# Moving the down-weight stores of a dequantization pipeline onto one queue, with four output buffers

## The chip, the cores and the metric

The kernel runs on the eight cores of one Trainium2 chip. Each core takes one of eight sequences of 4096 tokens, and the cores do not talk to each other: each dequantizes all weights for itself. The metric is device time in microseconds of the slowest core.

Engines are called TensorE (matrix products), VectorE, ScalarE, GpSimd and SP (in the profile PE, DVE, ACT, POOL, SP). SP computes nothing; it issues transfers. ScalarE and GpSimd issue transfers too, from the same instruction stream that holds their computing.

## The reference, cut to what matters

One layer, width 2048. A layer norm feeds attention (16 heads of 128, latent keys and values of 64, causal) and, beside it, a gated feed-forward block of inner width 5632 whose weights are packed four-bit numbers with a scale for every 128 inputs:

```python
xn = _layernorm(x, axis=-1)
x = x + _L0_attn_ref(xn, wq, wk_lat, wv_lat, k_expand, v_expand, proj_w) \
      + _L0_ffn_ref(xn, gate_up_packed, gate_up_scales, down_packed, down_scales)

# _L0_ffn_ref
w_gu = _dequant_fp4(gate_up_packed, gate_up_scales, GROUP_SIZE)
w_down = _dequant_fp4(down_packed, down_scales, GROUP_SIZE)
gate_up = jnp.einsum('bsh,oh->bso', x, w_gu)
gate, up = (gate_up[..., :I], gate_up[..., I:])
h = jax.nn.silu(gate) * up
y = jnp.einsum('bsi,hi->bsh', h, w_down)
rms = jnp.sqrt(jnp.mean(y * y, axis=-1, keepdims=True) + EPS)
return y / rms
```

## The kernel before

Each engine has one list of instructions, filled in the order in which the Python code records them, and works through it in that order. A transfer is an instruction in the list of the engine that issues it. Waits on semaphores stand in front of the instruction that needs them, so an engine that waits for a transfer's source to be ready does nothing else in the meantime.

There are four stages with a barrier between them.

1. Layer norm, transposes, the q projection with its rotation, and the latent keys and values, in 8 slabs of 512 tokens. In a slab each of 16 q blocks (dc) loads its weights wqb on SP's queue, multiplies (L591), is copied by ScalarE (L598), and rotated (L558 to L567, recorded one block later).
2. Attention, head by head, in 8 query tiles (qt) of 512. A tile runs over its key blocks of 128: scores (L799), exponentials on ScalarE (L804 to L817), row sums (L828) and the product with the values (L830). At its end come Ln and Exp of the row sums on ScalarE (L845, L847), a broadcast of the result by TensorE (L850), a copy of it to rbcs (L853) and the scaling of the output (L855), both on VectorE. The broadcast lands in the first of two score buffers, so the next tile's first scores wait for rbcs.
3. The output projection.
4. The down projection of the feed-forward block, with the weights wdn read from wdn_s.

Two kinds of work are pumped into stages 1 to 3, that is, recorded a few units at a time between the instructions of the stage. An f0 unit (mk_f0_unit) dequantizes 128 x 1024 weights: six operations on VectorE (L375 to L389), two on GpSimd (L392, and L395, which writes the buffer f0wo), then the store of the result to DRAM. There are 264 units: 176 for the gate and up weights, each with one store on GpSimd's queue, then 88 for the down weights, each with eight stores of 128 x 128, alternately on SP and ScalarE (L402 to L407 of the code; the profile gives them all the line of the helper, L176). A slab of stage 1 pumps 2 units in each of its four token blocks and 1 in each q block, 24 in all; then each query tile pumps 3 until none is left. GpSimd issues the loads of packed weights two units ahead.

An f1 unit (mk_f1_unit) is one block of 128 gate and 128 up columns over 1024 tokens: 32 gate matmuls and 32 up matmuls (L683), Silu on ScalarE (L691), the product with up on VectorE (hb, L694) and two stores of hb on SP. Its weights guw come in eight loads on SP, recorded one unit ahead. From stage 2 on, f1 units are pumped: one at the head's start, one at the end of each query tile.

At the end of a query tile the order in the code is: scores and sums, three f0 units with all their stores, one f1 unit with the loads of the next one's weights ahead of it, then Ln, Exp, the broadcast, rbcs and the scaling. So in heads 0 to 2 ScalarE's list holds the f0 stores ahead of Silu, Ln and Exp; SP's list holds f0 stores, then guw loads, then hb stores; and VectorE's list holds 18 f0 operations ahead of hb and rbcs. In the last slab of stage 1, SP's list alternates between stores of a unit and the load of the next wqb.

f0wo has two buffers. Before GpSimd writes one, the stores of the unit two earlier must have landed.

Of the kernel before, what the change touches and what calls it, by code (L numbers as in the profile page):

```python
# [9 lines left out]
BF16 = mybir.dt.bfloat16  # L10
# [234 lines left out]
def build_program(cfg, dbg=False, upto=9, f2n=9):  # L245
# [44 lines left out]
    with stack:  # L290
        P = Prog(nc, stack)

        def mksb(st_, name, shape, dt):
            return st_.enter_context(nc.sbuf_tensor(name, shape, dt))
# [33 lines left out]
        OSL = 1024  # L328
        f0s = contextlib.ExitStack()
# [5 lines left out]
            f0t[nm] = (mksb(f0s, "f0" + nm, [128, OSL], dt), Buf("f0" + nm))  # L335
        f0byt = [(mksb(f0s, f"f0byt{i}", [128, OSL], U16), Buf(f"f0byt{i}")) for i in range(2)]
        f0sm = [(mksb(f0s, f"f0sm{i}", [128, OSL], F16), Buf(f"f0sm{i}")) for i in range(2)]
        f0wo = [(mksb(f0s, f"f0wo{i}", [128, OSL], BF16), Buf(f"f0wo{i}")) for i in range(2)]

        f0_units = []  # L340

        def mk_f0_unit(bytes_d, scales_d, w_out_d, wB, ncols, bc, sl, hi, ui):
            c0 = sl * OSL
            n = min(ncols, c0 + OSL) - c0
            byt, bB = f0byt[(ui // 2) % 2]
            smt, sB = f0sm[(ui // 2) % 2]
            sh = 2 if hi else 6
            msk = 0x80 if hi else 0x8
            sgs = -0.015625 if hi else -0.25
            ab = "b" if (ui % 2) else "a"  # L350
            d1, b1 = f0t["d1"]
            d2, b2 = f0t["d2" + ab]
            d3, b3 = f0t["d3" + ab]
            d4, b4 = f0t["d4"]
            d5, b5 = f0t["d5" + ab]
            p1, pb1 = f0t["p1" + ab]
            p2, pb2 = f0t["p2"]
            wo, woB = f0wo[ui % 2]

            def load():  # L360
                if not hi:
                    P.dma("pool", byt[:, 0:n], bytes_d[bc * 128:(bc + 1) * 128, c0:c0 + n], bB)
                    P.dma("pool", smt[0:64, 0:n],
                          scales_d[2 * bc:2 * bc + 1, c0:c0 + n].broadcast_to((64, n)), sB)
                    P.dma("pool", smt[64:128, 0:n],
                          scales_d[2 * bc + 1:2 * bc + 2, c0:c0 + n].broadcast_to((64, n)),
                          sB, fresh=False)

            def work():
                orow = bc * 128 + hi * ((C if w_out_d is wgu_sd else I) // 2)  # L370
                nh = n // 2
                mask32 = 0x01C001C0
                msk32 = (msk << 16) | msk
                sgsh = 12 if msk == 0x8 else 8
                P.op("dve", lambda e, nh=nh: e.tensor_scalar(  # L375
                    d1[:, 0:n].bitcast(I32), byt[:, 0:n].bitcast(I32), sh, mask32,
                    ALU.logical_shift_left, ALU.bitwise_and), rd=[bB], wr=[b1])
                P.op("dve", lambda e: e.tensor_scalar(  # L378
                    d2[:, 0:n], d1[:, 0:n], 0x3F00, None, ALU.add), rd=[b1], wr=[b2])
                P.op("dve", lambda e: e.tensor_scalar(  # L380
                    d3[:, 0:n], d2[:, 0:n].bitcast(BF16), 2.0, 1.0,
                    ALU.mult, ALU.subtract), rd=[b2], wr=[b3])
                P.op("dve", lambda e, msk32=msk32: e.tensor_scalar(
                    d4[:, 0:n].bitcast(I32), byt[:, 0:n].bitcast(I32), msk32, None,
                    ALU.bitwise_and), rd=[bB], wr=[b4])
                P.op("dve", lambda e, sgsh=sgsh: e.tensor_scalar(
                    d5[:, 0:n].bitcast(I32), d4[:, 0:n].bitcast(I32), sgsh, 0x3F803F80,
                    ALU.logical_shift_left, ALU.bitwise_or), rd=[b4], wr=[b5])
                P.op("dve", lambda e: e.tensor_tensor(  # L389
                    p1[:, 0:n], d2[:, 0:n].bitcast(BF16), d3[:, 0:n], ALU.min),  # L390
                    rd=[b2, b3], wr=[pb1])
                P.op("pool", lambda e: e.tensor_tensor(  # L392
                    p2[:, 0:n], p1[:, 0:n], d5[:, 0:n], ALU.mult),
                    rd=[pb1, b5], wr=[pb2])
                P.op("pool", lambda e: e.tensor_tensor(  # L395
                    wo[:, 0:n], p2[:, 0:n], smt[:, 0:n], ALU.mult),
                    rd=[pb2, sB], wr=[woB])
                if w_out_d is wgu_sd:
                    P.store("pool", w_out_d[orow:orow + 128, c0:c0 + n], wo[:, 0:n],
                            woB, wB)  # L400
                else:
                    cch = orow // 128  # L402
                    for j in range(n // 128):
                        P.store("sp" if j % 2 == 0 else "act",
                                w_out_d[(c0 // 128 + j) * 128:(c0 // 128 + j + 1) * 128,
                                        cch * 128:(cch + 1) * 128],
                                wo[:, j * 128:(j + 1) * 128], woB, wB)  # L407
            return load, work

        ui = 0  # L410
        n_gate_units = [0]
        for (bytes_d, scales_d, w_out_d, wB, ncols, nbc) in (
                (gub_d, gus_d, wgu_sd, dB["wgu"], 2 * I, cfg.NBC_GU),
                (dnb_d, dns_d, wdn_sd, dB["wdn"], C, cfg.NBC_DN)):
            nsl = (ncols + OSL - 1) // OSL
            for bc in range(nbc):
                for sl in range(nsl):
                    for hi in (0, 1):
                        f0_units.append(mk_f0_unit(bytes_d, scales_d, w_out_d, wB,
                                                   ncols, bc, sl, hi, ui))  # L420
                        ui += 1
            if w_out_d is wgu_sd:
                n_gate_units[0] = ui
# [688 lines left out]
```

How the kernel before makes its waits and increments, by code:

```python
            def f(e):  # L221
                seen = {}
                for wts, fn, ev, inc in recs:
                    byname = {}
                    for (sem, val) in wts:
                        k = id(sem)
                        if byname.get(k, (None, -1))[1] < val:
                            byname[k] = (sem, val)
                    for k, (sem, val) in byname.items():
                        if seen.get(k, -1) >= val:
                            continue
                        e.wait_ge(sem, val)
                        seen[k] = val
                    if fn is None:
                        continue
                    inst = fn(e)
                    if inc:
                        inst.then_inc(ev[0], inc)
```

## Time and profile before

| what | us |
|---|---|
| median of 5 runs | 10970.56 |
| lowest and highest of them | 10266.64, 11257.54 |
| the profiled execution, its own time | 10316.02 |
| its span, from the first to the last instruction, slowest core | 10314.5 |
| the same for the other cores | 10211.2 to 10283.2 |
| busy of that span: TensorE, VectorE, ScalarE, GpSimd | 7740.0, 2663.9, 2632.6, 1490.2 |

Rows of the profile name the line of the kernel, the engine, the operation and the tiles, as out<-in. Times are in microseconds from the start of the span, durations of single instructions in a tile's view in nanoseconds. In square brackets stands how long the engine was idle before, and what ended that; "issue" there means that the profile shows nothing that the engine waited for. ACTq and SPq are the queues on which ScalarE and SP issue transfers; a transfer's issue is not counted as busy time. PEld is TensorE's loading of weights.

### The profile page before, as it was taken

The page shows a single profiled execution, that of the slowest core. Times are in us where ns is not written, and L with a number is a line of the kernel's source. Part 1 is how long each engine was busy: PE and PEld are TensorE (multiplying, and loading weights), DVE is VectorE, ACT ScalarE, POOL GpSimd, SP SyncE. Part 2 cuts the span into 40 slices and gives each one's busy share as a digit, 9 for nine tenths or more (in the row PEclk, how much of TensorE's full clock was granted, in tenths as well). Part 3 has the DMA queues.
Part 4 walks back from the last instruction along what each step waited for, and adds up shares of the span by engine and source line. Part 5 has one row for each costly group of instructions (what it writes and reads, how often), then busy time and mean ns, then how long its engine had stood idle before and what let it go on. Part 6 is the DMA issues. An engine that isn't in the chain of part 4 may idle for free.

```text
span 10314.5 us, 98238 instructions; the slowest of 8 cores (10211.2 to 10314.5 us)
## 1 busy us (share of the span) xinstructions
PE 7740.0 (75%) x29821; PEld 2849.0 (28%) x30408; DVE 2663.9 (26%) x4704; ACT 2632.6 (26%) x4179; POOL 1490.2 (14%) x1104
## 2 busy tenths in 40 slices
PE   3445445666668888888888888888588768998985
PEld 1112111122222222222222222222233323333432
DVE  5888884333330111101111011110100110111111
ACT  1111110333234444444444444444000000000000
POOL 5677663322320000000000000000000000000000
PEclk8777767878789989999999998989799989978987
DMA  7445444222321121111121112121333333324332
GB/s 198 145 143 152 146 134 117 64 61 56 71 54 41 44 62 43 44 41 44 47 63 39 41 44 49 44 56 41 115 102 102 110 122 117 124 94 144 131 110 86
DMA packets 1106883, 888.52 MB, mean 86 GB/s; under 512 B 876115, under 2 KB 1005140, under 8 KB 1082452
## 3 DMA queue, kind: packets, MB, share of 16 engines
q1 hardware_dynamic: 960020, 570.69, 20.4%
q10 hardware_dynamic: 109056, 196.13, 6.0%
q0 software_dynamic: 37312, 115.38, 3.8%
q8 instruction: 276, 4.52, 0.2%
q14 instruction: 219, 1.79, 0.1%
HBM read 640.79 MB, written 241.17 MB: 86 GB/s over the span
## 4 chain that ended last, share of the span: by engine, by line
PE 59%; DVE 16%; issue 9%; ACT 6%; DMA 6%; POOL 2%; SPq 1%; ACTq 1%; DVEq 1%; POOLq 0%
PE yd L1045 12%; PE gp L683 11%; PE up L683 10%; PE smp L828 6%; PE yps L830 5%; PE ap L904 5%; PE sp L799 4%; ACT pt L817 3%; DVE f0d2b L378 2%; PE qp L591 2%; DVE f0d3b L380 1%; DMA ht<-h_s 1%; SPq L176 1%; DVE f0d2a L378 1%; DMA ysl<-y_s 1%
## 5 line engine op out<-in xcount | busy, mean ns | idle before, releaser
L817 ACT ACTIVATE pt<-sp,nbias 128x512 bf16<-128x512 f32 x1792 | 1217.5, 686 | 1096.2 <-PE sp L799 1058.4
L1045 PE MATMUL yd<-ht,dnw 128*128 128x512 bf16 x5511 | 1346.3, 406 | 67.6 <-DMA dnw<-wdn_s 35.0
L683 PE MATMUL gp<-xfq,guw 128*128 128x512 bf16 x5499 | 1303.8, 395 | 20.0 <-DMA guw<-wgu_s 8.3
L683 PE MATMUL up<-xfq,guw 128*128 128x512 bf16 x5499 | 1237.1, 379 | 7.0
L828 PE MATMUL smp<-pt,onesb 128*1 128x512 bf16 (+3 forms) x2304 | 886.1, 385 | 363.6 <-DVE pt L808 108.6
L799 PE MATMUL sp<-qh,ktb 128*128 128x512 bf16 (+3 forms) x2224 | 854.0, 394 | 127.5 <-DVE rbcs L853 120.5
L694 DVE TENSOR_TENSOR hb<-sil,up 128x1024 bf16<-128x1024 bf16 x176 | 215.0, 1222 | 2675.9 <-PE up L683 2436.2
L830 PE MATMUL yps<-pt,vtb 128*128 128x512 bf16 (+3 forms) x2272 | 901.2, 397 | 0.0
L1045 PEld LDWEIGHTS yd<-ht,dnw 128*128 128x128 bf16 x5632 | 570.4, 103 | 814.7 <-issue 361.7
L683 PEld LDWEIGHTS gp<-xfq,guw 128*128 128x128 bf16 x5632 | 564.3, 101 | 699.0 <-issue 111.2
L591 PE MATMUL qp<-xnT,wqb 128*128 128x512 bf16 x2008 | 577.5, 451 | 222.3 <-DMA wqb<-wqb_s 134.2
L904 PE MATMUL ap<-pwb,ysl 128*128 128x512 bf16 x2008 | 479.2, 399 | 344.7 <-DMA ysl<-y_s 263.1
L683 PEld LDWEIGHTS up<-xfq,guw 128*128 128x128 bf16 x5632 | 551.2, 98 | 664.4
L691 ACT ACT_TABLE_LOAD x145 | 186.0, 1283 | 1956.2 <-PE gp L683 1400.8
L808 DVE TENSOR_TENSOR pt<-pd,tri 128x128 bf16<-128x128 bf16 x512 | 115.5, 226 | 2200.1 <-ACT pd L804 1615.0
L1059 ACT ACTIVATE y<-ybf 128x512 bf16<-128x512 bf16 x128 | 80.6, 629 | 2014.9 <-DVE ybf L1056 2014.9
L395 POOL TENSOR_TENSOR f0wo<-f0p,f0sm 128x1024 bf16<-128x1024 bf16 x264 | 579.7, 2196 | 64.6 <-POOL f0p L392 62.7
L828 PEld LDWEIGHTS smp<-pt,onesb 128*1 128x1 bf16 x2304 | 182.5, 79 | 1418.5 <-issue 1418.5
L537 PE MATMUL trp<-ident,xnm 128*128 128x128 bf16 x512 | 115.6, 267 | 489.7 <-DVE xnT L541 264.2
L850 PE MATMUL sp<-rsum,onesf 1*128 1x512 f32 x256 | 165.5, 730 | 322.0 <-ACT rsum L847 322.0
L392 POOL TENSOR_TENSOR f0p<-f0p1a,f0d5a 128x1024 bf16<-128x1024 bf16 x132 | 284.2, 2153 | 772.7 <-DVE f0p1a L389 768.2
L830 PEld LDWEIGHTS yps<-pt,vtb 128*128 128x128 bf16 x2304 | 222.1, 96 | 590.5 <-issue 559.4
(92 smaller groups left out, 5702.0 us busy)
## 6 DMA issues: line engine op xcount, KB each, us to landing
guw<-wgu_s SPq DMA_DIRECT2D x1408, 128.0 KB, 2.9
dnw<-wdn_s ACTq DMA_DIRECT2D x64, 1408.0 KB, 7.5
wqb<-wqb_s SPq DMA_DIRECT2D x112, 512.0 KB, 5.2
wgu_s<-f0wo POOLq DMA_DIRECT2D x176, 256.0 KB, 2.9
h_s<-hb SPq DMA_DIRECT2D x352, 128.0 KB, 1.8
ht<-h_s SPq DMA_DIRECT2D x8, 5632.0 KB, 25.9
xts<-x SPq DMA_DIRECT2D x32, 1024.0 KB, 7.7
xq<-x ACTq DMA_DIRECT2D x64, 512.0 KB, 6.7
```

The source lines that it names most:

```text
L378: P.op("dve", lambda e: e.tensor_scalar(d2[:, 0:n], d1[:, 0:n], 0x3F00, None, ALU.add), rd=[b1], wr=[b2])
L392: P.op("pool", lambda e: e.tensor_tensor(p2[:, 0:n], p1[:, 0:n], d5[:, 0:n], ALU.mult), rd=[pb1, b5], wr=[pb2])
L395: P.op("pool", lambda e: e.tensor_tensor(wo[:, 0:n], p2[:, 0:n], smt[:, 0:n], ALU.mult), rd=[pb2, sB], wr=[woB])
L591: last = e.matmul(qps[dp][:, j * QW:(j + 1) * QW], wqb_s[dp][:, cc * 128:(cc + 1) * 128], xnT_s[p][:, cc * SLAB + j * QW: cc * SLAB + (j + ...
L683: last = e.matmul(tgt[:, m * MW:(m + 1) * MW], guw_s[op_][:, cc * 256 + col: cc * 256 + col + 128], xf_s[:, cc * TQ + m * MW: cc * TQ + (m ...
L694: P.op("dve", lambda e, jp=jp: e.tensor_tensor(hb_s[jp][:], sil_s[:], ups[:], ALU.mult), rd=[silB, upsB], wr=[hbB[jp]])
L799: P.op("pe", lambda e, sp_=sp_, kc=kc, qt=qt, q0=q0, hp=hp: e.matmul(sps[sp_][:, q0:QT], ktb_s[:, kc * 128:(kc + 1) * 128], qh_s[hp][:, qt ...
L817: P.op("act", lambda e, sp_=sp_, pp=pp: e.activation(pt_s[pp][:], sps[sp_][:], AF.Exp, bias=cs["nbias"][:, 0:1], scale=SCALE), rd=[spsB[sp ...
L828: e.matmul(smp[:, q0:QT], cs["onesb"][:], pt_s[pp][:, q0:QT], start=(kc == 0), stop=(kc == kmax - 1))
L830: return e.matmul(yps[:, q0:QT], vtb_s[:, kc * 128:(kc + 1) * 128], pt_s[pp][:, q0:QT], start=(kc == 0), stop=(kc == kmax - 1))
L904: last = e.matmul(aps[ccs // 2][:, (ccs % 2) * 512:(ccs % 2) * 512 + 512], ysl_s[:, hd * 512 + jb * 128: hd * 512 + jb * 128 + 128], pwb_s ...
L1045: last = e.matmul(yds[tti][:, m * DW:(m + 1) * DW], dnw_s[ccp][:, ic * 128:(ic + 1) * 128], ht_s[tti][:, ic * TT + m * DW:(ic) * TT + (m + ...
```

## The change

The buffer f0wo gets four copies instead of two, and unit ui uses copy ui % 4. All eight stores of a down unit are issued by SP, where before every second one was issued by ScalarE. Nothing else differs.

```diff
-        f0wo = [(mksb(f0s, f"f0wo{i}", [128, OSL], BF16), Buf(f"f0wo{i}")) for i in range(2)]
+        f0wo = [(mksb(f0s, f"f0wo{i}", [128, OSL], BF16), Buf(f"f0wo{i}")) for i in range(4)]
...
-            wo, woB = f0wo[ui % 2]
+            wo, woB = f0wo[ui % 4]
...
                     for j in range(n // 128):
-                        P.store("sp" if j % 2 == 0 else "act",
+                        P.store("sp",
                                 w_out_d[(c0 // 128 + j) * 128:(c0 // 128 + j + 1) * 128,
                                         cch * 128:(cch + 1) * 128],
                                 wo[:, j * 128:(j + 1) * 128], woB, wB)
```

## Rows read from the trace of the kernel before

**Rows 1.** The waits: engine, line, releaser, total us, times, longest us.

```profile
ACT L691 <- issue: 555.4, 24, 25.6
PE sp L850 <- ACT rsum L847: 322.0, 24, 16.0
```

**Rows 2.** Tile view of f0wo, SP's stores: duration ns min/median/max, first and last.

```profile
L176 SPq DMA_DIRECT2D wdn_s<-f0wo x352: 319/432/1449, 1557.0 to 3061.4; - x176
```

**Rows 3.** Timeline, fourth query tile of head 0: start us, us, engine, what.

```profile
1928.54 7.07 PE L683 MATMUL gp<-xfq,guw 128*128 128x512 bf16 x31
...
1935.44 7.07 PE L683 MATMUL up<-xfq,guw 128*128 128x512 bf16 x32
...
1935.84 14.85 ACTq L176 DMA_DIRECT2D wdn_s<-f0wo  x12
...
1943.42 0.68 DVE L389 TENSOR_TENSOR f0p1b<-f0d2b,f0d3b 128x1024 bf16<-128x1024 bf16 x1
...
1946.63 2.12 POOL L395 TENSOR_TENSOR f0wo<-f0p,f0sm 128x1024 bf16<-128x1024 bf16 x1 [0.20 <-POOL f0p L392]
...
1950.76 4.91 SPq L176 DMA_DIRECT2D guw<-wgu_s  x8
1950.78 1.28 ACT L691 ACT_TABLE_LOAD   x1 [23.00 <-issue]
...
1953.34 1.22 DVE L694 TENSOR_TENSOR hb<-sil,up 128x1024 bf16<-128x1024 bf16 x1 [9.23 <-ACT sil L691]
...
1955.97 2.04 PE L850 MATMUL sp<-rsum,onesf 1*128 1x512 f32 x2 [13.46 <-ACT rsum L847]
1958.12 0.69 DVE L853 COPY rbcs<-sp 128x512 f32<-128x512 f32 x1 [3.56 <-PE sp L850]
...
1958.96 1.01 PE L799 MATMUL sp<-qh,ktb 128*128 128x512 bf16 x2 [0.94 <-DVE rbcs L853]
```

**Rows 4.** Timeline, the end of a query tile of head 3, TensorE.

```profile
3241.03 6.85 PE L683 MATMUL gp<-xfq,guw 128*128 128x512 bf16 x31
...
3254.72 1.12 PE L850 MATMUL sp<-rsum,onesf 1*128 1x512 f32 x2
...
3256.94 0.59 PE L799 MATMUL sp<-qh,ktb 128*128 128x512 bf16 x2 [1.09 <-DVE rbcs L853]
```

**Rows 5.** Chain of waits: first gate matmuls of heads 0, 3, 4 (start, us, what).

```profile
1771.62 9.62 PE gp L683 x31
...
3091.47 8.48 PE gp L683 x31
...
3412.37 8.46 PE gp L683 x31
```

**Rows 6.** Views of lines L564 and L561, VectorE: duration ns min/median/max.

```profile
L564 DVE TENSOR_TENSOR rs<-rop,sqb x128: 677/684/693, 119.9 to 1719.6; 128x512 bf16<-128x512 f32 x128
...
L561 DVE TENSOR_TENSOR rs<-qsc,cqb x128: 415/418/2221, 119.6 to 1717.5; 128x512 bf16<-128x512 bf16 x128
```

**Rows 7.** Transfers: queue, count, KB each, median us from issue to landing.

```profile
guw<-wgu_s SPq DMA_DIRECT2D x1408, 128.0 KB, 2.9
...
wdn_s<-f0wo SPq DMA_DIRECT2D x352, 32.0 KB, 1.6
```

**Rows 8.** Timeline, second query tile of head 0, TensorE: first scores, first gate matmuls.

```profile
1824.86 1.01 PE L799 MATMUL sp<-qh,ktb 128*128 128x512 bf16 x2 [0.94 <-DVE rbcs L853]
...
1835.45 7.07 PE L683 MATMUL gp<-xfq,guw 128*128 128x512 bf16 x32
```

**Rows 9.** Timeline, last slab of stage 1, one turn of SP and TensorE.

```profile
1586.92 1.75 SPq L176 DMA_DIRECT2D wdn_s<-f0wo  x4
...
1588.82 0.33 SPq L176 DMA_DIRECT2D wqb<-wqb_s  x1
...
1594.71 3.61 PE L591 MATMUL qp<-xnT,wqb 128*128 128x512 bf16 x16 [3.21 <-DMA wqb<-wqb_s]
...
1608.47 1.75 SPq L176 DMA_DIRECT2D wdn_s<-f0wo  x4
```

## The prediction, made before the changed kernel was run

> **What bounds the kernel now.** I read the profile in this order: the waits, to see which engine stands idle for what; the tile view of f0wo, because that is the buffer the change touches; the timeline of one query tile in which units are pumped; the same stretch of a later head, where none is left; and the last slab of the first stage.
>
> The first waits to see are two that come exactly 24 times [rows 1]: ScalarE idle 555.4 us before L691 (the Silu that closes a gate/up unit), and TensorE idle 322.0 us before L850, waiting for ScalarE's rsum. 24 is the number of query tiles in heads 0 to 2. Of the 264 units the first stage pumps 8 x 24 = 192, and the other 72 go out three to a query tile. All 72 are down units (gate units end at 176), so each has four stores on ScalarE's queue.
>
> The tile's timeline shows how the two waits hang together [rows 3]. The gate matmuls start at 1928.54 and the up matmuls end at 1935.44 + 7.07 = 1942.51. ScalarE's twelve stores run from 1935.84 to 1950.69: GpSimd ends the third unit at 1946.63 + 2.12 = 1948.75 and the last stores follow. Only then, at 1950.78, does ScalarE load the table for Silu; then come Silu, Ln, Exp, the broadcast on TensorE at 1955.97, rbcs at 1958.12 and the next tile's scores at 1958.96. The table load's idle time is put down to "issue", but it ends where the stores end: the gate result had been there since about 1935.6. TensorE stood still from 1942.51 to 1955.97. From the gate to the next scores this tile takes 1958.96 - 1928.54 = 30.42 us.
>
> In head 3, with no unit left, the same stretch takes 3256.94 - 3241.03 = 15.91 us, and the broadcast follows the up matmuls without a gap [rows 4]. So in heads 0 to 2 the bound is not TensorE, but ScalarE waiting in its own queue for GpSimd.
>
> **The change part by part.** *ScalarE's 352 stores go.* The 72 x 4 = 288 of heads 0 to 2 free the stretch above. What is late next? ScalarE can start its table load when the gate matmuls end. In head 3 its whole chain is ready by the end of the up matmuls, so the broadcast could start at 1942.51. VectorE is next: its 18 operations for the three units stand ahead of hb and rbcs in program order, and the last ends at 1943.42 + 0.68 = 1944.10 [rows 3], 15.56 us after the gate began. Behind it come hb (1.22 us), rbcs (0.69 us) and the gaps as they are now (0.08, 0.08 and 0.15 us): 15.56 + 1.22 + 0.69 + 0.31 = 17.78 us. Before it was 30.42, so a tile gains 12.64 us, and 24 tiles gain 303 us.
>
> Bounds of this term: if the VectorE work cost nothing, the stretch would be head 3's 15.91 us, a gain of 24 x 14.51 = 348 us. A second way to the upper bound: heads 0 to 2 take 3091.47 - 1771.62 = 1319.85 us, head 3 takes 320.90 [rows 5]; 1319.85 - 3 x 320.90 = 357 us. At the low end, GpSimd still works until 1948.75, beside hb and rbcs. If these had to wait for it, a tile would lose 1948.75 - 1944.10 = 4.65 us of its gain, 112 us in all. The nearest row is L564, which like hb and ytb reads one operand from PSUM: its 128 runs took 677 to 693 ns. L561, in the same loop of the first stage but with both operands in SBUF, went from 415 to 2221 ns, so GpSimd was there to hold it up [rows 6]. hb, rbcs and ytb are of the first kind, so I take no loss and keep 112 us for the range.
>
> *SP gets those stores.* It issues them at a median of 432 ns [rows 2]. In heads 0 to 2 that is 12 more a tile, but two thirds of them lie in SP's wait for GpSimd. Behind the third unit stand 8 instead of 4 stores, and behind these the eight loads of the next gate/up weights (guw) and the two h stores. Counted from the gate's start: GpSimd ends at +20.2, eight stores at 0.432 us end at +23.7, the eight loads (4.91 us) at +28.6 [rows 3], and the last lands 2.9 us later [rows 7], at +31.5. They are wanted by the next tile's gate, at 17.8 us plus that tile's scores. The shortest such tile is the second of a head, with scores for 1835.45 - 1824.86 = 10.59 us [rows 8]: wanted at +28.4, so the gate is 3.1 us late. The up matmuls then end at 13.97 + 3.1 = 17.1 us, hb and rbcs follow, and the stretch ends at about 19.3 instead of 17.8: 1.5 us, once a head, 5 us in all. The third tile has half as many scores again and covers it. The first tile of a head has a gate/up unit of its own ahead of it, without stores, and covers it too. Bounds: nothing, or 3.1 us in all 24 tiles, 74 us.
>
> *The last slab of the first stage.* There 16 down units go out, one after each q block, and SP carries the loads of wqb behind the stores. The chain is visible [rows 9]: stores at 1586.92, the wqb load at 1588.82, the q matmuls that waited for it at 1594.71, then the rope, a unit on VectorE and GpSimd, and the stores at 1608.47. One turn spans two units and passes one group of four stores of 1.75 us on SP. With eight in the group a turn is 1.75 us longer: 8 turns, 14 us lost. ScalarE's own stores are not on this chain, so their removal gives nothing here. Bounds: nothing, or 28 us if every unit pays.
>
> *Four f0wo buffers instead of two.* GpSimd's write now waits for the stores of four units ago rather than two. In the tile shown, the third unit is written from 1946.63, while the first unit's stores were free to go from 1935.8 [rows 3], and there are only eight of them, 3.5 us of issue. So the wait is already covered by the middle unit, and also with all the stores on SP. I cost it at nothing; a store queue about 7 us later would end that cover.
>
> The Trainium skill, "DMA: Bandwidth & Descriptors", section "Issuing engines are not separate DMA queues", says that starting transfers from several engines saves only the time the sequencers need to issue them, which is usually small beside the transfer. By that rule alone this change would shift issue time from one queue to another and the sum would be close to nothing. The rule is silent on what stands behind a store that waits, and that is what the rows show here.
>
> **Sum.** -303 + 5 + 14 = -284 us. The profiled execution took 10316.0 us, of which 10314.5 are span; less 284 gives 10032, and I say 10030 us. That execution lies at the fast end of the five runs shown (10267 to 11258, median 10971): the forecast is for an execution of that kind.
>
> **Rivals.** *A: GpSimd still holds VectorE.* hb and rbcs wait for the third unit's end. The gain is 303 - 112 = 191 us, the time about 10316 - 191 + 19 = 10144. For it: VectorE's unit operations do stretch beside GpSimd, as L561 does. Against it: L564's 677 to 693 ns [rows 6].
>
> *B: only issue time moves.* Something else that I don't see also waits for GpSimd's end, so the Silu chain starts at 1948.75 instead of 1950.78. Then 24 x 2.03 = 49 us are gained and 19 lost: about 10286, no change. This is what the rule of that page would come to. For it: there is an "issue" in the wait's row, which names no releaser [rows 1]. Against it: the ScalarE stores end 0.09 us before the table load, and no operand of Silu, Ln or Exp comes from GpSimd.
>
> *C: SP becomes the bound, slower.* If 24 stores on one queue landed one after the other at their issue-to-landing time of 1.6 us [rows 7], they would take 38 us from +7.3, and eight loads at 2.9 us another 23: the next gate not before +69. A head now takes 1319.85 / 3 = 440 us, 55 a tile with its preamble; eight tiles of 69 are 552 us, at least 112 more a head, 336 in all: about 10650. It decides against the change once the weights come later than some 55 us after the previous gate. Against it: SP already issues eight loads of 128 KB in 4.91 us, so transfers of one queue overlap, and a store has a quarter of those bytes.
>
> **How the numbers follow.** Main case 0.79, A 0.08, B 0.07, C 0.06. The main case's own range is 9955 (357 us) to 10090 (the full 28 us in the slab and about 50 us of the late weights). To leave out no more than 2 in 10 the range goes up to A: 9955 to 10145. Over 2%, about what a measurement of this kernel can tell from no change, is 206 us: the main case is faster, A and B are within 2%, C is slower. Hence 0.79, 0.15, 0.06.
>
> **What would show it.** Right: ScalarE's wait before L691 put down to the gate matmuls in all tiles, TensorE's 322 us before L850 gone; gate to next scores near 17.8 us in heads 0 to 2 with rbcs behind VectorE's unit work; heads of about 440 - 101 = 339 us; the last slab some 14 us longer, with TensorE waiting for wqb. Wrong: hb or rbcs longer than 1.22 and 0.69 us, or starting with GpSimd's end (A); the broadcast still behind GpSimd (B); gate matmuls waiting for guw in most tiles (C).

## The result, and the profile after

The changed kernel is faster: its time is 0.9703 of the time before, 95% interval 0.9558 to 0.9848. The interval lies below 1 but reaches above 0.98, so it does not settle whether the gain is more than 2%, as the main case had it. Its profiled execution took 9990.5 us, with a span of 9988.9, where before it was 10316.0 and 10314.5. The median of its six runs is 10386.6 us (9987.8 to 11014.1) against 10992.3 for ten runs of before; these medians mix in executions in which one die had a low TensorE clock, and the ratio leaves such executions out.

The first thing to read is the list of waits of the changed kernel (engine, line, releaser, total us, times, longest us):

```profile
ACT L691 <- PE gp L683: 1618.7, 145, 151.7
...
PE qp L591 <- DMA wqb<-wqb_s: 150.9, 27, 13.6
...
PE gp L683 <- DMA guw<-wgu_s: 29.4, 5, 10.8
```

Both waits of [rows 1] are gone. All 145 waits of ScalarE before L691 are now put down to the gate matmuls. A small new wait has come up: of the five gate blocks that wait for guw (two before, 8.3 us in all), three are the second tiles of heads 0 to 2, with waits of 5.35, 4.60 and 4.80 us. The longest, 10.8 us, stands at the first gate of head 0, where the kernel before waited 7.07.

Next, the tile that [rows 3] showed, the fourth of head 0, in the changed kernel (timeline: start us, us, engine, what):

```profile
1904.00 7.07 PE L683 MATMUL gp<-xfq,guw 128*128 128x512 bf16 x32
1904.08 0.43 DVE L378 TENSOR_SCALAR f0d2b<-f0d 128x1024 uint16<-128x1024 uint16 x1
...
1906.78 2.12 POOL L392 TENSOR_TENSOR f0p<-f0p1b,f0d5b 128x1024 bf16<-128x1024 bf16 x1 [18.17 <-DVE f0p1b L389]
1907.02 2.17 DVE L378 TENSOR_SCALAR f0d2a<-f0d 128x1024 uint16<-128x1024 uint16 x1
...
1911.15 1.28 ACT L691 ACT_TABLE_LOAD   x1 [7.91 <-PE gp L683]
1911.30 16.60 SPq L176 DMA_DIRECT2D wdn_s<-f0wo  x24
...
1917.90 1.12 PE L850 MATMUL sp<-rsum,onesf 1*128 1x512 f32 x2
1918.88 0.68 DVE L389 TENSOR_TENSOR f0p1b<-f0d2b,f0d3b 128x1024 bf16<-128x1024 bf16 x1
1919.48 1.21 DVE L694 TENSOR_TENSOR hb<-sil,up 128x1024 bf16<-128x1024 bf16 x1
...
1920.61 0.68 DVE L853 COPY rbcs<-sp 128x512 f32<-128x512 f32 x1
...
1921.44 1.01 PE L799 MATMUL sp<-qh,ktb 128*128 128x512 bf16 x2 [2.42 <-DVE rbcs L853]
1922.09 2.12 POOL L395 TENSOR_TENSOR f0wo<-f0p,f0sm 128x1024 bf16<-128x1024 bf16 x1 [0.20 <-POOL f0p L392]
...
1928.05 4.96 SPq L176 DMA_DIRECT2D guw<-wgu_s  x8
```

The table load for Silu comes as soon as the gate matmuls end, the broadcast follows the up matmuls, and then rbcs waits behind VectorE's last unit operation and hb. From the gate to the next scores it is 1921.44 - 1904.00 = 17.44 us, where it was 30.42. GpSimd writes the third unit after the next tile's scores have begun, and of the queues shown only SP's stores still stand behind it.

How the change is spread over the kernel is seen in a view by stretches. The first is of the kernel before (core 0), the second of the changed one (core 5), each the slowest core of its execution; the columns are the stretch, its length, busy time of TensorE, its weight loads, VectorE, ScalarE and GpSimd, then the granted TensorE clock, the share of the transfer engines and GB/s. The stretches are: up to the first gate matmul; heads 0 to 2; from there to the last broadcast of attention; to the first matmul of the last stage; the last stage.

```profile
0.00:1771.00 1771.00, 812.54 (x2944) 328.88 (x2992) 1330.47 (x2096) 223.84 (x505) 1124.32 (x858) 0.74 0.51 150
1771.00:3091.00 1320.00, 879.59 (x3129) 279.58 (x3192) 468.85 (x698) 428.94 (x657) 365.87 (x246) 0.80 0.26 61
3091.00:7250.00 4159.00, 3624.00 (x13519) 1188.39 (x13792) 479.81 (x1124) 1853.85 (x2839) 0.00 (x0) 0.92 0.19 46
7250.00:8551.00 1301.00, 919.72 (x4016) 406.73 (x4096) 135.50 (x115) 34.02 (x33) 0.00 (x0) 0.87 0.40 117
8551.00:10314.00 1763.00, 1504.15 (x6215) 645.40 (x6336) 249.23 (x672) 91.97 (x145) 0.00 (x0) 0.86 0.33 112
```

```profile
0.00:1784.00 1784.00, 817.38 (x2992) 327.66 (x2992) 1342.12 (x2096) 224.42 (x505) 1131.15 (x858) 0.74 0.51 149
1784.00:2797.00 1013.00, 856.92 (x3190) 275.19 (x3190) 464.88 (x696) 429.14 (x657) 365.98 (x246) 0.90 0.32 78
2797.00:6957.00 4160.00, 3654.79 (x13793) 1187.58 (x13794) 480.52 (x1126) 1855.59 (x2839) 0.00 (x0) 0.91 0.19 47
6957.00:8265.00 1308.00, 928.05 (x4098) 407.66 (x4097) 135.56 (x115) 34.05 (x33) 0.00 (x0) 0.87 0.39 116
8265.00:9988.00 1723.00, 1468.84 (x6336) 635.46 (x6336) 248.79 (x672) 91.97 (x145) 0.00 (x0) 0.89 0.35 115
```

Heads 0 to 2 became 307 us shorter, and the two middle stretches are within 7 us. The first stage is 13 us longer and the last 40 us shorter, but these are two different cores. Core by core, heads 0 to 2 are 301 to 307 us shorter on all eight, 1316.8 us before and 1013.6 after by the median of the cores. The first stage ends at 1756 to 1792 us before and at 1768 to 1785 after, on core 5 at 1784.6 in both. The last stage, of which no instruction was changed, takes 1675 to 1763 us before, at a granted clock of 0.91 to 0.86, and 1668 to 1724 after. So the change's own work is about 303 us in heads 0 to 2, less what it costs in the first stage; the 40 us of the last stage are none of it.

What the change cost in the first stage lies in its last slab, where SP's stores stand ahead of the loads of wqb. The first and last q blocks of that slab on core 5, before and then after:

```profile
1557.82 5.55 PE L591 MATMUL qp<-xnT,wqb 128*128 128x512 bf16 x16 [0.48 <-DVE xnT L541]
...
1726.14 5.03 PE L591 MATMUL qp<-xnT,wqb 128*128 128x512 bf16 x16 [8.45 <-DMA wqb<-wqb_s]
```

```profile
1544.57 5.58 PE L591 MATMUL qp<-xnT,wqb 128*128 128x512 bf16 x16 [0.48 <-DVE xnT L541]
...
1724.64 5.99 PE L591 MATMUL qp<-xnT,wqb 128*128 128x512 bf16 x16 [11.92 <-DMA wqb<-wqb_s]
```

From the first to the last block it is 168.3 us before and 180.1 us after on this core: 11.8 us lost. From the start of the first block to the end of the last, the eight cores take 165.5 to 175.6 us before and 181.8 to 187.7 after; the loss on a core is 8.7 to 17.0 us, with a median of 14.7.

### The profile page after: what moved, and what is told of

Its sections match the earlier page's. It is cut to its first block, busy times and chain, and to the rows that moved or that the text cites. A ratio compares the mean times of both kernels' runs of the same rounds, so it can differ in the third digit from the quotient of the medians.

```text
span 9988.9 us, 98743 instructions; the slowest of 8 cores (9904.1 to 9988.9 us)
## 1 busy us (share of the span) xinstructions
PE 7726.0 (77%) x30408; PEld 2833.6 (28%) x30408; DVE 2671.9 (27%) x4704; ACT 2635.2 (26%) x4179; POOL 1497.1 (15%) x1104
## 4 chain that ended last, share of the span: by engine, by line
PE 62%; DVE 16%; issue 8%; DMA 6%; ACT 5%; SPq 2%; POOL 1%; DVEq 1%; ACTq 0%; POOLq 0%
PE yd L1045 13%; PE gp L683 12%; PE up L683 11%; PE smp L828 6%; PE yps L830 6%; PE ap L904 5%; PE sp L799 4%; ACT pt L817 3%; PE qp L591 2%; DVE f0d2b L378 2%; SPq L176 2%; DVE f0d3b L380 1%; DMA ht<-h_s 1%; DVE f0d2a L378 1%; DVE hb L694 1%
## 5 line engine op out<-in xcount | busy, mean ns | idle before, releaser
L1045 PE MATMUL yd<-ht,dnw 128*128 128x512 bf16 x5632 | 1313.3, 395 | 54.1 <-DMA dnw<-wdn_s 34.7
L799 PE MATMUL sp<-qh,ktb 128*128 128x512 bf16 (+3 forms) x2304 | 881.4, 392 | 144.0 <-DVE rbcs L853 144.0
L591 PE MATMUL qp<-xnT,wqb 128*128 128x512 bf16 x2048 | 583.8, 450 | 225.4 <-DMA wqb<-wqb_s 150.9
L395 POOL TENSOR_TENSOR f0wo<-f0p,f0sm 128x1024 bf16<-128x1024 bf16 x264 | 586.1, 2220 | 62.9 <-POOL f0p L392 62.6
L392 POOL TENSOR_TENSOR f0p<-f0p1a,f0d5a 128x1024 bf16<-128x1024 bf16 x132 | 284.6, 2156 | 678.6 <-DVE f0p1a L389 673.4
L591 PEld LDWEIGHTS qp<-xnT,wqb 128*128 128x128 bf16 x2048 | 226.5, 112 | 560.6 <-issue 413.7
```

The lines of the kernel that those rows point to most:

```text
L392: P.op("pool", lambda e: e.tensor_tensor(p2[:, 0:n], p1[:, 0:n], d5[:, 0:n], ALU.mult), rd=[pb1, b5], wr=[pb2])
L395: P.op("pool", lambda e: e.tensor_tensor(wo[:, 0:n], p2[:, 0:n], smt[:, 0:n], ALU.mult), rd=[pb2, sB], wr=[woB])
L591: last = e.matmul(qps[dp][:, j * QW:(j + 1) * QW], wqb_s[dp][:, cc * 128:(cc + 1) * 128], xnT_s[p][:, cc * SLAB + j * QW: cc * SLAB + (j + ...
L799: P.op("pe", lambda e, sp_=sp_, kc=kc, qt=qt, q0=q0, hp=hp: e.matmul(sps[sp_][:, q0:QT], ktb_s[:, kc * 128:(kc + 1) * 128], qh_s[hp][:, qt ...
L1045: last = e.matmul(yds[tti][:, m * DW:(m + 1) * DW], dnw_s[ccp][:, ic * 128:(ic + 1) * 128], ht_s[tti][:, ic * TT + m * DW:(ic) * TT + (m + ...
```

## The experiments

The theory: ScalarE's stores waited for GpSimd in ScalarE's own list, ahead of Silu, Ln and Exp, and with them gone VectorE's unit operations set the stretch. The rivals: the two more buffers did it; only issue time moved, whichever queue has the stores; GpSimd or SP is what sets the stretch now. "Heads 0 to 2" is always the time from the first gate matmul of head 0 to that of head 3, "the q loop" the time from the first to the last q block of the last slab, both read from a core whose granted clock was as in the profiles above.

**Four buffers, stores as before.** The edit against the kernel before:

```diff
-  ... for i in range(2)]          # f0wo
+  ... for i in range(4)]
-            wo, woB = f0wo[ui % 2]
+            wo, woB = f0wo[ui % 4]
```

> Only the four f0wo buffers; the stores alternate between SP and ScalarE as before. Theory (the time is lost because ScalarE's stores wait for GpSimd ahead of Silu in ScalarE's own list): nothing changes; heads 0 to 2 take 1320 us from the first gate matmul of head 0 to that of head 3, ScalarE waits about 555 us before L691, TensorE about 322 us before L850, the time is that of before within 1%. Rival (the buffers are what helps): heads 0 to 2 come down by a clear part of the 307 us that the change brought, to 1170 us or less.

Measured: heads 0 to 2 took 1316.3 us, and the waits of core 0 are those of [rows 1]:

```profile
ACT L691 <- issue: 554.3, 24, 25.6
PE sp L850 <- ACT rsum L847: 321.4, 24, 16.1
```

The buffers alone change nothing here.

**All stores on SP, two buffers.**

```diff
-                        P.store("sp" if j % 2 == 0 else "act",
+                        P.store("sp",
```

> All stores on SP, two f0wo buffers as before. Theory: as the changed kernel; heads 0 to 2 take 1013 us, the q loop of the last slab 180 us, because the first unit's eight stores go out while the middle unit is computed. Rival (the buffers are needed once SP has all stores): GpSimd waits before L395 for stores, some 3 us in every one of 24 tiles; as GpSimd's end is no longer waited for, this shows first in later guw loads, and heads 0 to 2 take 1020 to 1090 us.

Measured: heads 0 to 2 took 1013.9 us, the one execution 10030.8 us. GpSimd did not wait for a store of a down unit at all; the only stores it waited for are those of the gate units, wgu_s (view of L395, core 0: waits by what ended them, us, times):

```profile
  POOL f0p L392: 62.0, 259
  DMA wgu_s<-f0wo: 7.9, 4
```

So the whole effect on heads 0 to 2 is in the one line that names the queue, and the four buffers add nothing to it.

**All stores on ScalarE.** Against the changed kernel:

```diff
-                        P.store("sp",
+                        P.store("act",
```

> All eight stores of a down unit on ScalarE, none on SP, four buffers. Theory: Silu waits for GpSimd and for eight stores instead of four behind it; heads 0 to 2 take 1320 + 24 x 1.8 = about 1363 us, and the q loop of the last slab gets shorter than the 162 us of before, since wqb stands behind no store (120 to 150 us). Rival (one queue or two, only the issue time moves): heads 0 to 2 as in the changed kernel, 1013 us, or at most 24 x 3.6 = 86 us more.

Measured: heads 0 to 2 took 1365.3 us (core 5), 1363 expected. The waits:

```profile
ACT L691 <- issue: 600.9, 24, 27.5
...
PE sp L850 <- ACT rsum L847: 370.7, 24, 17.9
...
PE qp L591 <- DMA wqb<-wqb_s: 62.6, 18, 10.8
```

The two waits are back and 46 and 49 us longer, four more stores a unit behind GpSimd's last result. With all stores on one queue in both kernels, on ScalarE's here and on SP's in the changed one, heads 0 to 2 differ by 352 us. The Trainium skill, "DMA: Bandwidth & Descriptors", section "Issuing engines are not separate DMA queues", says that starting transfers from several engines saves only the time of issuing them. The runs do not agree with taking that as the whole cost: four more issues a tile behind GpSimd's end, at some 0.45 us, are 24 x 1.8 = 43 us and account for the step from 1320 to 1365, but not for the one from 1013 to 1320. At the same time the q loop fell to 103.5 us, below the expected 120 to 150, and TensorE's wait for wqb from 150.9 to 62.6 us.

**The last slab's stores on ScalarE, the rest on SP.**

```diff
-                        P.store("sp",
+                        P.store("act" if ui < 192 else "sp",
```

> As the changed kernel, but the 16 down units of the last slab of the first stage put all their stores on ScalarE; heads 0 to 2 on SP. Theory: the 18 us that the changed kernel loses in that slab, and part of what before lost there, are SP's stores ahead of the wqb loads; the q loop falls from 180 to 120 to 150 us, heads 0 to 2 stay at 1013 us, the total is 30 to 60 us below the changed kernel. Rival (ScalarE's copy of the next q block then waits for GpSimd in the same way, and the turn is as long): 160 to 180 us.

Measured on core 0, the first and last q block of the last slab:

```profile
1533.36 8.83 PE L591 MATMUL qp<-xnT,wqb 128*128 128x512 bf16 x32 [0.48 <-DVE xnT L541]
...
1636.06 3.62 PE L591 MATMUL qp<-xnT,wqb 128*128 128x512 bf16 x16
```

102.7 us against 180.1: 77 us less in the q loop, and heads 0 to 2 stay at 1013.7. The same order on a queue can be harmless in one stage and not in another. Ahead of wqb loads a waiting store holds TensorE up; in that stage ScalarE has one copy per block to make, and its waiting costs less. It does not cost nothing: behind the last q block 13 of the 77 us are lost again. From the slab's first q block to the first gate of head 0, the median of the cores is 224.2 us before, 235.5 in the changed kernel and 170.3 here. So SP's stores cost the kernel before 54 us there already, more than the 11 that the change added by this account, and without them the changed kernel's stage is 65 us shorter. The whole executions took 10071.4 to 10938.2 us; the 30 to 60 us expected below the changed kernel cannot be read from them.

**ScalarE keeps its half of the stores, but behind the tile's Exp.** Against the kernel before, with four buffers; the edit in short:

```diff
+                        if j % 2 and ui >= 192:
+                            f0_late.append(st)      # st() is the P.store of before
+                        else:
+                            st()
...
+                    while f0_late:                  # after the op that writes rsum
+                        f0_late.pop(0)()
```

> Four buffers, stores alternating between SP and ScalarE as before, but in the query tiles ScalarE's stores are recorded behind the Exp that ends the tile, so Silu, Ln and Exp stand ahead of them. Theory (it is the place in ScalarE's list that costs, not which queue takes how many): the broadcast follows the up matmuls again and TensorE's wait of 322 us before L850 goes; what is left is that the next tile's exponentials wait for GpSimd's end and four stores, about 4 us a tile, so heads 0 to 2 take 1060 to 1110 us. Rival (ScalarE must be rid of the stores): 1250 to 1320 us.

Measured: heads 0 to 2 took 1105.3 us (core 3), at the upper end of what was expected. The line numbers of this kernel are larger by 6 to 8. A tile of core 3:

```profile
1906.06 7.07 PE L689 MATMUL gp<-xfq,guw 128*128 128x512 bf16 x32
...
1917.51 0.63 ACT L853 ACTIVATE rsum<-lsum 1x512 f32<-1x512 f32 x1
1917.59 10.55 ACTq L176 DMA_DIRECT2D wdn_s<-f0wo  x12
...
1919.96 1.12 PE L858 MATMUL sp<-rsum,onesf 1*128 1x512 f32 x2
```

The wait for rsum is gone although ScalarE has as many stores as before. What is left is the expected rest, the next tile's exponentials behind the stores:

```profile
ACT pt L823 <- issue: 210.2, 21, 12.8
```

This separates place from queue: of the 307 us between the two profiles, 215 come back by moving the stores within ScalarE's list, and only the other 92 need another queue.

**Two units per tile.**

```diff
-                    f0_pump(3)
+                    f0_pump(2)
```

> As the changed kernel, but two units per query tile instead of three, so that they last for 36 tiles instead of 24. Theory (after the change the stretch from the gate to the next scores is set by VectorE's 18 operations ahead of hb and rbcs): with 12 operations they end before the up matmuls, the stretch falls from 17.4 to 15.9 us, heads 0 to 2 take 965 to 980 us, heads 3 and 4 stay at 321 to 324 us; 35 to 45 us less in all. Rival (GpSimd or SP sets the stretch): the stretch stays near 17 us and lasts for 36 tiles, the sum of heads 0 to 4 stays within 10 us.

The granted clock in heads 0 to 2 was 0.91 to 0.92 on cores 2 to 5 and 0.75 to 0.77 on the others. On core 2 a tile looks like this:

```profile
1864.01 8.56 PE L683 MATMUL gp<-xfq,guw 128*128 128x512 bf16 x32
...
1872.35 0.68 DVE L389 TENSOR_TENSOR f0p1b<-f0d2b,f0d3b 128x1024 bf16<-128x1024 bf16 x1
1879.41 1.12 PE L850 MATMUL sp<-rsum,onesf 1*128 1x512 f32 x2
1879.65 1.22 DVE L694 TENSOR_TENSOR hb<-sil,up 128x1024 bf16<-128x1024 bf16 x1 [6.62 <-PE up L683]
1880.79 0.68 DVE L853 COPY rbcs<-sp 128x512 f32<-128x512 f32 x1
1881.62 0.59 PE L799 MATMUL sp<-qh,ktb 128*128 128x512 bf16 x2 [1.09 <-DVE rbcs L853]
```

VectorE now ends its unit work early and waits 6.6 us for the up matmuls. This tile's gate block is one of the longer ones, 8.56 us, and its stretch 17.61 us; in most tiles the gate block takes 7.07 and the stretch 16.1 us. Heads 0 to 2 took 965.7 us, heads 0 to 4 together 1601.3 us against 1658.0: 57 us less. On cores 3 to 5 the gain over heads 0 to 4 is 42 to 50 us; 35 to 45 were expected.

**Four units per tile.** The same line with f0_pump(4).

> As the changed kernel, but four units per query tile, which then last for 18 tiles. Theory (VectorE's unit operations ahead of hb and rbcs set the stretch from the gate to the next scores): one more unit adds VectorE's 6.5 us for it, the stretch is 24 us in 18 tiles instead of 17.4 in 24, heads 0 to 2 take 963 + 18 x 8 = about 1110 us, 95 us more than the changed kernel although the units end sooner. Rival (TensorE and ScalarE set it, units are covered): 16 to 18 us, heads 0 to 2 at or below 1013 us.

Measured on core 2:

```profile
1918.91 7.07 PE L683 MATMUL gp<-xfq,guw 128*128 128x512 bf16 x31
...
1932.81 1.12 PE L850 MATMUL sp<-rsum,onesf 1*128 1x512 f32 x2
...
1940.30 0.68 DVE L389 TENSOR_TENSOR f0p1b<-f0d2b,f0d3b 128x1024 bf16<-128x1024 bf16 x1
1940.90 1.22 DVE L694 TENSOR_TENSOR hb<-sil,up 128x1024 bf16<-128x1024 bf16 x1
1942.03 0.68 DVE L853 COPY rbcs<-sp 128x512 f32<-128x512 f32 x1
1942.86 1.01 PE L799 MATMUL sp<-qh,ktb 128*128 128x512 bf16 x2 [8.93 <-DVE rbcs L853]
```

1942.86 - 1918.91 = 23.95 us, 24 expected, and heads 0 to 2 took 1111.4 us, 1110 expected. The three readings, 16.1, 17.4 and 24.0 us for two, three and four units, are what a floor set by TensorE and above it VectorE's unit operations give. After the change VectorE is the bound of this stretch, but GpSimd still has a hand in it: in the changed kernel's tile L378 took 0.43 us while GpSimd stood idle and 2.17 beside GpSimd's L392. Over all of heads 0 to 2 the median of L378 is 2.15 to 2.16 us and that of L380 2.21 to 2.28. In the tile shown four of these six operations are stretched so, by some 7 of the 15.56 us that VectorE's unit work takes from the gate's start. That without this VectorE would be done before the up matmuls is an estimate from these rows; no run tested it.

**The guw loads ahead of the stores.** In each query tile, in short:

```diff
+                    f1_loads()          # the eight guw loads of the next unit
                     f0_pump(3)
-                    f1_pump(1)          # recorded these loads itself
+                    f1_pump(1)
```

> As the changed kernel, but in each query tile SP's eight guw loads are recorded ahead of the three units' stores. Theory (the changed kernel's gate matmuls wait about 5 us for guw in the second tile of heads 0 to 2, because the loads stand behind 24 stores): these three waits go, heads 0 to 2 fall from 1013 by 5 to 15 us, the single wait of 11 us at the first gate of head 0 stays. Rival (the loads are late because of the transfers themselves and not of their place): the waits stay.

Measured: on cores 4 and 5, whose granted clock in heads 0 to 2 was 0.90, no gate of a second tile waited, and heads 0 to 2 took 1000.2 and 998.8 us, some 14 less than in the changed kernel. On the other cores that clock was 0.76 to 0.80 and heads 0 to 2 took 1041 to 1074 us, which says nothing on the loads. The text that follows speaks of a low clock on all cores; for heads 0 to 2 that is wrong of these two. Once more:

> The same edit as the kernel with the guw loads ahead of the stores, whose execution had a low TensorE clock on all cores, so that its gate blocks were longer and hid the loads. Theory: on a core with the usual clock the waits of about 5 us for guw in the second tile of heads 0 to 2 go, heads 0 to 2 fall from 1013 by 5 to 15 us. Rival: the waits stay, heads 0 to 2 within 4 us of 1013.

Measured on core 2: no gate waits in the second tile, and heads 0 to 2 took 996.2 us, 17 less than in the changed kernel; 5 to 15 were expected. All eight cores took 994.7 to 997.3 us. Of its two executions one took 9926.6 us.

**Put together.** The last slab's stores on ScalarE and the loads first, and, in the other kernel, two units per tile as well:

> The changed kernel with the last slab's stores on ScalarE and the guw loads ahead of the stores; three units per tile. Theory: the two gains add up, 77 us in the slab and 17 us in heads 0 to 2, about 94 us below the changed kernel: 9890 us in an execution like its profiled one, 0.955 to 0.963 of before. Rival (TensorE's clock gives some of it back): less than 60 us.

> The changed kernel with the last slab's stores on ScalarE, the guw loads ahead of the stores and two units per tile. Theory: the three gains add up: 77 us in the slab, 40 to 50 us in heads 0 to 2 together for the other two, so 115 to 130 us below the changed kernel, about 9865 us in an execution like its profiled one, 0.955 to 0.960 of before. Rival (with the units spread over 36 tiles and the slab shorter something else comes up, SP's stores or the clock): less than 90 us.

> The same kernel as the one with all three edits, whose executions so far all had one die at a low TensorE clock. Theory: on dies at the usual clock the q loop of the last slab takes 103 us and heads 0 to 4 take about 1600 us, where the changed kernel has 180 and 1658; 135 us below the changed kernel, about 9855 us, 0.95 to 0.96 of before. Rival (spreading the units makes the low clock permanent): again no execution with both dies at the usual clock, and none under 10300 us.

The fastest execution of the first was 9922.5 us, 65 below the fastest of the changed kernel (9987.8), where 94 were expected. Of the 29 that are missing, 13 are what the slab loses again behind its q loop; the rest is open. The kernel with the loads first alone had already an execution of 9926.6 us, so these single executions do not show the slab's gain in the whole time; the last stage alone differs by 56 us between the cores of the changed kernel's profile. The first nine executions of the kernel with all three edits took 10446.3 to 10757.3 us and decided nothing. The next six gave 0.9619 of before, interval 0.9488 to 0.9750, and a fastest execution of 9868.9 us, 119 below the changed kernel's, where 135 were expected. The intervals of this kernel and the changed one overlap, so that it beats the changed kernel is seen in the stretches and in single executions, not settled by the ratio. The rival stated for this run, no execution under 10300 us, fell with that one.

## Why the prediction was right or wrong

**The mechanism** was as forecast: two waits put down to 24 tiles, one queue behind them, and VectorE next in line. The kernel with all stores on ScalarE and the one with the moved stores show that it is the place of the stores in ScalarE's list; the two and four units show VectorE.

**The main term**, 12.64 us a tile, measured 30.42 - 17.44 = 12.98 in the tile shown. On core 5 the 24 stretches add up to 733.7 us before and 422.5 after, 311 less instead of 303. VectorE's unit work ends 15.56 us after the gate's start in both kernels; only the gaps were mis-sized. I carried over 0.08 us ahead of hb and of rbcs from a VectorE that had been waiting, while one that is busy starts each of them 0.08 us before the record of the one ahead has ended.

**The late guw loads** were found in the right place, the second tile of each head, and mis-sized: 5 us in the prediction, 17 by the run with the loads first. The step that failed here took the gate 3.1 us late and let VectorE's work hide half of it. The wait before the gate is 4.6 to 5.4 us, and the gate block behind it is longer:

```profile
1838.25 8.96 PE L683 MATMUL gp<-xfq,guw 128*128 128x512 bf16 x32 [5.35 <-DMA guw<-wgu_s]
```

8.96 us instead of 7.07: TensorE's granted clock was 0.50, the lower of its two levels, from 1835.3 to 1842.1 us, and 1.00 behind that. The up matmuls then end 16 us after the late gate, VectorE has long been done, and all of the delay counts: the wait and a stretch that is 0.6 to 1.3 us longer than 17.44, some 5.8 us a head.

**The slab** was sized at 14 us and measured 14.7 by the median of the eight cores, 8.7 to 17.0 on single ones. That ScalarE's removal gives nothing there was right; what I did not see is that the stage would have been better off the other way round, by some 65 us.

**The buffers** at nothing: right, shown by the first two experiments.

**The sum** in the stretches touched: 303 - 5 = 298 was forecast for heads 0 to 2 and 303 measured; with the slab it is 284 forecast and about 289 measured. Within heads 0 to 2 of core 5, the 24 stretches gave 311 us. The scores ahead of the second tiles' gates, which hold the waits for guw, took 13 us more. The other scores and the head starts took 8 us less, which I did not trace further; together that is 306 us on this core.

**The time.** The profiled executions differ by 325.5 us, 15% more than forecast, and 9990.5 lies inside the range of 9955 to 10145; about 40 us of the difference is the last stage, which the change does not touch. The median of the six runs, 10386.6, lies 242 us above the range. The step that failed is the first term of the sum: I took the profiled execution, 10316.0 us, for the time, although the median shown of before was 10971, over 600 us above it. I did say that the forecast was for an execution of that kind, but the sum and the range had no term for any other. In its place the runs show three executions of the changed kernel at 9987.8 to 10056.9 us, all inside the range, and three at 10716.4 to 11014.1; nine more on record took 10527 to 11024. So an execution of the forecast kind came in three of fifteen, and the median is not one of them. What makes the others longer was not tested and stays open.

**The rivals.** A is out: rbcs took 678 to 692 ns in all 128 cases although GpSimd is now at work beside it in 20 of them, and hb 1209 to 1223 ns in all 176. The Trainium skill, "SBUF — State Buffer", section "Who interferes with whom", says that a VectorE instruction with at most one input in SBUF, outside the two-port modes, does not contend with GpSimd; for these two rows the trace agrees. B is out with the wait before L691 and the 307 us. C is out as a bound, but its beginning is there, in the waits for guw.

## What to carry to other kernels

In this kernel a store issued from a computing engine's list cost the wait for its source far more than its issue: look at what stands behind it in that list. Before moving it, look in the same way at the list it moves to, stage by stage, since the queue with nothing urgent behind the store can be another one in each stage. When the wait went, the next bound here was the engine whose operations are recorded ahead of the last ones of the tile, and the number of units per tile was the knob.

## What the runs showed of the hardware

The granted clock of heads 0 to 2 rose from 0.80 to 0.90 as TensorE's idle time of about 13 us in each tile went away. TensorE's busy time there fell from 879.6 us, with some records missing, to 856.9, and nearly all of that is the broadcast: its 48 matmuls took 49.0 us before, a median of 1120 ns behind the idle time, and 26.9 us after, 640 ns right behind the up matmuls.

The three gate blocks behind waits of 4.6 to 5.4 us took 8.96 to 9.67 us instead of 7.07. I had counted waits only, and not what TensorE's clock adds behind them. A long gate block alone is no sign of a wait, though: in the first tile of each head it took 8.21 to 8.56 us without one on this core, and 8.24 to 8.71 before.

Beside GpSimd L378, which reads and writes SBUF, took 2.17 us instead of 0.43, while rbcs and hb, which read the matmuls' results, kept their time.
